# A windowed-attention layer: the scores in 32x32 tiles of TensorE, one exponential per pair of heads, and new orders on the engines

### Which function is being tuned?

```
corr = einsum('bhid,bhjd->bhij', g, g) / (|g_i| |g_j| + 1e-8)     # g = x Wg^T + bg
corr = (corr * m + 1) / 2                    # m: j <= i and j >= i - 128
denom = mean_j(corr) + 0.5
fitness = 1 / (denom * sum_i(1 / denom))
attn = softmax(where(m, corr * fitness_i, -1e10))
x = layernorm(x + (attn @ v) Wo^T + bo)
# feed forward: every operand of its three products is rounded to FP4, blockwise
scale = max(max|xb| / 6, 1e-12); q = grid(|xb / scale|) * sign * scale
h = silu(xq Wg_q^T) * (xq Wu_q^T);  x = layernorm(x + hq Wd_q^T)
```

### What was edited?

- `scores` cuts each head's band into tiles of 32 keys. For each group of 32 keys it computes only the 160 (or, in the second block of keys, 128 down to 32) queries that can see one of them. The mask is added in the same tiles on the three 32 x 32 squares at the band's edges, after the scores. The places outside are filled with the mask's value once, by VectorE, before the first step.
- `exps` takes both heads of a pair, in two of the three banks, in one activation; the next pair's scores wait for that activation.
- Rounding h to the grid: ScalarE computes the step (an absolute value with scale and offset), GpSimd's h/scale gets the opposite sign, and VectorE does two passes per half in place of four.
- On VectorE the quantizing of x stands ahead of the low parts of A, and the gene sizes of t+3 go earlier; on GpSimd the three Newton steps stand together and the passes over h later; on ScalarE one copy of the values and the seventh pair's exponential stand after the copies of the genes and values.

```diff
 ZS = 256.0
...
+        def pair_banks(x, p):
+
+            return ((0, 1), (0, 2), (1, 2))[(PAIRS * x + p) % 3]
+
...
-                    rstd(t - 2, mv1, ve1, rstd1, nm1, nb1, s_ln1, 5 * (t - 2) + 5, s_rs1)
+                    newton(t + 2)
                 if live(t + 1):
 
                     pool.wait_ge(s_fit, 8 * (t + 1) + 8)
...
-                    h_over_scale(t - 3, 0)
+                if live(t - 2) and t != B + 1:
+                    rstd(t - 2, mv1, ve1, rstd1, nm1, nb1, s_ln1, 5 * (t - 2) + 5, s_rs1)
                 if live(t + 2):
...
-                for k in range(2):
-                    hd = 2 * p + k
-                    act.wait_ge(s_sc, H * x + hd + 1)
-                    act.activation(Pm[:, group % PR, hd % 4, :], S[:, (H * x + hd) % 3, 0:SCW],
-                                   ACT.Exp, scale=1.0 / ZS).then_inc(s_exp, 1)
+                b0, b1 = pair_banks(x, p)
+                act.wait_ge(s_sc, PAIRS * x + p + 1)
+                act.activation(Pm[:, group % PR, 2 * (p % 2):2 * (p % 2) + 2, :], S[:, b0:b1 + 1:b1 - b0, 0:SCW],
+                               ACT.Exp, scale=1.0 / ZS).then_inc(s_exp, 1)
 
...
+            def step_of_h(x, k):
+
+                if x == 0 and k == 0:
+                    act.wait_ge(s_off, 1)
+                act.wait_ge(s_hn, NT * x + k + 1)
+                act.activation(hu[:, k], hn[:, k], ACT.Abs, bias=off[:, :], scale=STEP).then_inc(s_hu, 1)
...
                 exps(t, 4)
+                if live(t - 3):
+                    step_of_h(t - 3, 0)
                 if live(t + 1):
                     act.wait_ge(s_B, t + 2)
                     act.activation(BT[:, (t + 1) % 2].rearrange("p c t -> p (c t)"), WB16, ACT.Copy).then_inc(s_BT, 1)
+                if live(t - 3):
+                    step_of_h(t - 3, 1)
 
...
-                    values_out(t, 0)
-
-                exps(t, 6)
                 if t == -1:
+                    act.wait_ge(s_far, 3 * (P // KG - 1))
...
                     pe.wait_ge(s_BT, x + 1)
-                need(pe, s_exp, H * x + 2 * p - 1)
-                pair = [(2 * p + k, (H * x + 2 * p + k) % 3) for k in range(2)]
-                for hd, bank in pair:
-                    pe.matmul(S[:, bank, 0:SCW], ident16[:, :], mask16[:, :], start=True, stop=False)
-                for kt, (q0, q1) in enumerate(((0, T), (T, SCW))):
+                need(pe, s_exp, PAIRS * x + p)
+                pair = [(2 * p + k, pair_banks(x, p)[k]) for k in range(2)]
+                for kt in range(NT):
                     for hd, bank in pair:
                         r, c = 32 * (hd % 4), hd // 4
-                        i = pe.matmul(S[:, bank, q0:q1], AT[r:r + 32, x % 2, c, kt * P:(kt + 1) * P],
-                                      BT[r:r + 32, x % 2, c, T - (q1 - q0):T], start=False, stop=(kt == 1))
-                        if kt == 1:
-                            i.then_inc(s_sc, 1)
+                        for k0 in range(0, P, KG):
+                            at, n = (k0, P + KG) if kt == 0 else (T + k0, P - k0)
+                            q = kt * P + k0
+                            pe.matmul(S[k0:k0 + KG, bank, at:at + n], AT[r:r + 32, x % 2, c, q:q + KG],
+                                      BT[r:r + 32, x % 2, c, q:q + n], start=(kt == 0), stop=False)
+                near = mask16[:, :].rearrange("p (b c) -> p b c", c=P)
+                for n, (hd, bank) in enumerate(pair):
+                    m = 32 * (hd % 4)
+                    for k0 in range(0, P, KG):
+                        i = pe.matmul(S[k0:k0 + KG, bank, 0:SCW].rearrange("p (b c) -> p b c", c=P)[:, :, k0:k0 + KG],
+                                      ident16[m:m + KG, m:m + KG], near[m:m + KG, :, m:m + KG],
+                                      start=False, stop=True)
+                i.then_inc(s_sc, 1)
 
             def values(x, c):
 
@@ -736,7 +762,7 @@
                     pe.wait_ge(s_gvc, x + 1)
                     if x == 0:
                         pe.wait_ge(c_pool, 23)
-                pe.wait_ge(s_exp, H * x + 4 * c + 4)
+                pe.wait_ge(s_exp, PAIRS * x + 2 * c + 2)
                 if c % 2 == 0:
                     need(pe, s_ot, 2 * x + c // 2)
                 for kt, (q0, q1) in enumerate(((0, T), (T, SCW))):
...
+                        dve.memset(S[k0:k0 + KG, :, a:b], MASKED).then_inc(s_far, 1)
             dve.wait_ge(ld_b, 16 * 3)
             dve.wait_ge(c_pool, 1)
             dve.tensor_scalar(bvrep[:, :], onesf[:, :], bvcol[:, 0:1], None, ALU.mult).then_inc(c_dve, 1)
@@ -1105,6 +1135,12 @@
...
+            def low_B(x):
+
+                dve.wait_ge(s_Bhi, x + 1)
+                need(dve, s_B, x)
+                dve.tensor_tensor(B16[:, :, 1:4:2, :], twice(Bf), B16[:, :, 0:3:2, :], ALU.subtract).then_inc(s_Blo, 1)
+
...
             def round_h(x, k, step):
 
 
-                n = 4 * (NT * x + k) + step
                 if step == 0:
-                    dve.wait_ge(s_hn, NT * x + k + 1)
-                    dve.tensor_scalar(hu[:, k].bitcast(I32), hn[:, k].bitcast(I32), 0x7F800000, None,
-                                      ALU.bitwise_and).then_inc(s_hr, 1)
-                    return
-                dve.wait_ge(s_hr, n)
-                if step == 1:
-                    dve.tensor_scalar(hu[:, k], hu[:, k], 1.0, ROUND, ALU.max, ALU.mult).then_inc(s_hr, 1)
-                elif step == 2:
+                    dve.wait_ge(s_hu, NT * x + k + 1)
                     need(dve, s_hq, NT * (x - 1) + k + 1)
-                    dve.tensor_tensor(hm[:, k], hn[:, k], hu[:, k], ALU.add).then_inc(s_hr, 1)
+                    op = ALU.add
                 else:
-                    dve.tensor_tensor(hm[:, k], hm[:, k], hu[:, k], ALU.subtract).then_inc(s_hr, 1)
+                    dve.wait_ge(s_hr, 2 * (NT * x + k) + 1)
+                    op = ALU.subtract
+                dve.scalar_tensor_tensor(out=hm[:, k], in0=hu[:, k], scalar=ROUND, in1=hm[:, k] if step else hn[:, k],
+                                         op0=ALU.max, op1=op).then_inc(s_hr, 1)
 
...
                     ln_aggr(t - 4, s_ln2, st2, mv2)
 
+                if t < 0 and live(t + 1):
+                    low_B(t + 1)
                 if live(t - 3):
                     gate(t - 3, 1)
                     up(t - 3, 1)
-
-                if live(t - 3):
-                    h_scale(t - 3, 0)
-                if live(t + 1):
-                    dve.wait_ge(s_Bhi, t + 2)
-                    need(dve, s_B, t + 1)
-                    dve.tensor_tensor(B16[:, :, 1:4:2, :], twice(Bf), B16[:, :, 0:3:2, :], ALU.subtract).then_inc(s_Blo, 1)
-                if live(t - 3):
-                    h_scale(t - 3, 1)
                 if live(t + 2):
 
                     dve.wait_ge(s_rn, 12 * (t + 2) + 12)
                     dve.wait_ge(s_gvc, t + 3)
                     need(dve, s_Alo, t + 2)
+                    need(dve, s_fit, 8 * (t + 2))
                     dve.tensor_tensor(gh[:, :, :],
                                       gv[:, (t + 2) % GVR, :, 0:H, 0:HD].rearrange("p n h d -> p n h d"),
                                       bc(rn[:, :], HD), ALU.mult).then_inc(s_gh, 1)
@@ -1242,94 +1267,88 @@
                     for k in range(3):
                         gene_size(1, k)
                 if live(t - 3):
+                    h_scale(t - 3, 0)
+                if t >= 0 and live(t + 1):
+                    low_B(t + 1)
+                if live(t - 3):
+                    h_scale(t - 3, 1)
                     h_scale(t - 3, 2)
-                if t == B:
+
+                if live(t - 2) and t < B:
+                    for step in range(4):
+                        quant_x(t - 2, step)
...
+                if live(t - 1):
                     dve.wait_ge(s_ob, t)
                     o = WA[:, 0:NT * H * OW].rearrange("p (q e) -> p q e", e=OW)
                     dve.reciprocal(orec[:, :], o[:, :, HD]).then_inc(s_on, 1)
+                if live(t - 2) and t < B:
+                    quant_x(t - 2, 4)
+                if live(t - 1):
                     dve.wait_ge(s_on, t)
                     need(dve, s_aT, t - 1)
                     dve.tensor_tensor(attn[:, :, :], o[:, :, 0:HD], bc(orec[:, :], HD), ALU.mult).then_inc(s_attn, 1)
-                if live(t - 2) and t != B + 1:
-                    quant_x(t - 2, 0)
-                    quant_x(t - 2, 1)
-                    quant_x(t - 2, 2)
-
-                if live(t - 1) and t < B:
-                    dve.wait_ge(s_ob, t)
-                    o = WA[:, 0:NT * H * OW].rearrange("p (q e) -> p q e", e=OW)
-                    dve.reciprocal(orec[:, :], o[:, :, HD]).then_inc(s_on, 1)
-                if live(t - 2) and t != B + 1:
-                    quant_x(t - 2, 3)
-                if live(t - 1) and t < B:
-                    dve.wait_ge(s_on, t)
-                    need(dve, s_aT, t - 1)
```

(123 more changed lines are left out.)

### What does the profiler show before the change?

The page is one execution under the profiler, slowest core; times in us unless marked ns, Lnnn a source line. Parts: engine busy times, 40 slices in busy tenths (PEclk is TensorE's granted clock), DMA queues, the critical chain, the costliest instruction groups (busy, mean ns, idle before and its releaser), DMA issues.

```text
span 387.0 us, 8906 instructions
## 1 busy us (share of the span) xinstructions
PE 329.3 (85%) x2964; PEld 196.2 (51%) x2964; DVE 285.6 (74%) x820; ACT 223.8 (58%) x499; POOL 188.2 (49%) x466
## 2 busy tenths in 40 slices
PE   6368878798899999999999999999998999967542
PEld 4234444454455565655565555555554556635331
DVE  1535356667879797979797979797979798886751
ACT  2034564566667776767676767777776777513210
POOL 7754033507274747374737373737373333541441
PEclk9999998899999999999999999999999999985655
DMA  4001000000010101010101010100000000000000
GB/s 117 27 1 29 14 2 3 27 2 29 0 30 3 42 1 42 0 46 1 42 0 45 1 43 2 43 0 30 3 30 0 29 3 27 15 0 14 15 14 19
DMA packets 12405, 7.64 MB, mean 20 GB/s; under 512 B 1026, under 2 KB 12356, under 8 KB 12356
## 3 DMA queue, kind: packets, MB, share of 16 engines
q1 hardware_dynamic: 12356, 7.03, 6.4%
HBM read 4.93 MB, written 2.10 MB: 18 GB/s over the span
## 4 chain that ended last, share of the span: by engine, by line
PE 30%; DVE 23%; POOL 20%; issue 17%; ACT 8%; POOLq 0%; ACTq 0%; DVEq 0%
PE OT L745 6%; PE S L722 5%; PE WA L871 4%; POOL nt L463 4%; PE S L726 3%; ACT Pm L561 3%; POOL rstd L496 3%; POOL nt L465 3%; POOL rn L470 3%; POOL nt L468 2%; DVE A L1274 2%; POOL B L510 2%; DVE xn L1166 2%; PE WB L784 2%; DVE h L1118 2%
## 5 line engine op out<-in xcount | busy, mean ns | idle before, releaser
L561 ACT ACTIVATE Pm<-S 128x384 f32<-128x384 f32 x256 | 111.7, 490 | 64.0 <-PE S L726 63.9
L722 PE MATMUL S<-mask,ident 128*128 128x384 f16 x256 | 65.8, 340 | 10.0 <-ACT Pm L561 7.8
L745 PE MATMUL OT<-Pm,gv 128*32 128x256 f32 (+1 forms) x1024 | 56.8, 341 | 0.0
L487 POOL TENSOR_TENSOR hq<-hm,hs 128x352 f32<-128x352 f32 x32 | 25.2, 789 | 63.8 <-DVE hm L1136 63.6
L726 PE MATMUL S<-BT,AT 32*128 32x256 f16 (+1 forms) x512 | 44.3, 252 | 0.0
L745 PEld LDWEIGHTS OT<-Pm,gv 128*32 128x32 f32 x1024 | 27.2, 111 | 21.4 <-issue 6.0
L726 PEld LDWEIGHTS S<-BT,AT 32*128 32x128 f16 x512 | 14.4, 93 | 43.0 <-issue 43.0
L722 PEld LDWEIGHTS S<-mask,ident 128*128 128x128 f16 x256 | 18.9, 99 | 33.7 <-issue 14.8
L840 PE MATMUL WD<-wdT,hqT 128*128 128x128 f32 (+1 forms) x192 | 29.5, 311 | 1.5 <-ACT hqT L614 1.5
L840 PEld LDWEIGHTS WD<-wdT,hqT 128*128 128x128 f32 (+1 forms) x192 | 26.3, 217 | 4.1 <-ACT hqT L614 2.2
L1112 DVE SCALAR_TENSOR_TENSOR hh<-th,WC 128x352 f32<-128x352 f32 x29 | 15.0, 518 | 17.7 <-ACT th L585 17.6
(11 more groups left out here) (160 smaller groups left out, 724.4 us busy)
## 6 DMA issues: line engine op xcount, KB each, us to landing
xT<-x_turned_dram SPq DMA_DIRECT2D x16, 128.0 KB, 2.2
x_res<-x_dram SPq DMA_DIRECT2D x16, 128.0 KB, 2.1
out_dram<-yo SPq DMA_DIRECT2D x16, 128.0 KB, 2.1
wf<-w_down_dram SPq DMA_DIRECT2D x1, 176.0 KB, 2.6
wgv<-wgv_dram SPq DMA_DIRECT2D x1, 128.0 KB
wf<-w_gate_dram SPq DMA_DIRECT2D x1, 128.0 KB, 2.2
wf<-w_up_dram SPq DMA_DIRECT2D x1, 128.0 KB, 2.2
woT<-wo_dram SPq DMA_DIRECT2D x1, 64.0 KB
```

What stands on the lines that cost most here:

```text
L487: pool.tensor_tensor(b3(hq[:, k, 0:I]), b3(hm[:, k]), bc(hs[:, k], QB), ALU.mult).then_inc(s_hq, 1)
L561: act.activation(Pm[:, group % PR, hd % 4, :], S[:, (H * x + hd) % 3, 0:SCW], ACT.Exp, scale=1.0 / ZS).then_inc(s_exp, 1)
L722: pe.matmul(S[:, bank, 0:SCW], ident16[:, :], mask16[:, :], start=True, stop=False)
L745: i = pe.matmul(OT[VP * g:VP * (g + 1), T - (q1 - q0):T], gv_flat[:, at:at + VP], Pm[:, (GROUPS * x + c) % PR, g, q0:q1], start=(kt == 0 a ...
```

### How long did it take before?

| what | before |
|---|---|
| time, median of 3 runs (lowest to highest) | 390.52 us (386.58 to 390.61) |
| time of the profiled execution | 388.84 us |
| its span, from the first to the last instruction | 387.0 us |
| busy share TensorE / VectorE / ScalarE / GpSimd | 85% / 74% / 58% / 49% |
| TensorE busy from 130 to 310 us | 173.08 of 180 us |
| VectorE, ScalarE, GpSimd busy from 130 to 310 us | 153.52, 128.78, 99.83 us |
| mean granted TensorE clock, whole span / 130 to 310 us / 350 to 387 us | 0.944 / 1.00 / 0.55 |
| one step of the pipeline (start of one mask matmul at 200.76, the same one at 219.98 us) | 19.2 us |

### What did the forecast say?

The prediction took TensorE, busy 173.08 of 180 us in the steady stretch, to bound the kernel. From 390.5 us it took 32 for the scores and 7 for the xm wait, and gave back 10: 361 us, range 340 to 386.

### What happened to the run time?

New time over old: 0.951, so faster.

| what | before | after |
|---|---|---|
| time, median (lowest to highest, 4 runs each) | 390.27 us (386.58 to 390.61) | 369.96 us (369.74 to 370.85) |
| ratio, 95% interval | | 0.951 (0.946 to 0.957) |
| time of the profiled execution / its span | 388.84 / 387.0 us | 369.97 / 368.1 us |
| TensorE busy, whole span | 329.3 us | 290.5 us |
| VectorE busy, whole span | 285.6 us | 266.5 us |

The kernel became 4.9% faster. A pair of heads takes far less of TensorE than before. The timeline of TensorE after the change shows a pair, as the earlier trace rows did: start, us, what.

The account below looks back on a forecast made before the run.

Parts of the forecast that it names:

- A pair of heads in 0.45 us: TensorE's mask and score matmuls: tiles cut a pair from 0.70 to an estimated 0.45 us, saving 0.25 x 128 = 32 us.
- The rival: TensorE's scores: small matmuls bound by their number, 24 x 49 ns = 1.19 us per pair, near 446 us; slower 0.12.
- The wait for xm mostly goes: TensorE's wait for VectorE's xm, 3.8 us in the steady stretch, about 7 us over sixteen items, should mostly go.
- What TensorE saves is worth nearly its full size until another engine takes over: Steady stretch, 130 to 310 us: TensorE busy 173.08 of 180 us, so savings in the scores count almost fully.
- 10 us given back because scores wait for the exponentials of a whole pair: TensorE waits until both heads are done, as two consecutive pairs share a bank: 10 us given back.
- The shorter rounding was counted only as help for xm: VectorE loses four of eight rounding passes and quantizes earlier, helping remove the xm wait of about 7 us.
- The sum: Whole kernel: 390.5 - 32 (scores) - 7 (wait for xm) + 10 (waiting for both heads) = 361 us.

### Why was the prediction right, and where its parts were wrong?

The forecast was 361 us (340 to 386), faster with a chance of 0.83; 369.96 us was measured. Direction and range held. The main cause of the outcome is the tiled scores together with the shorter VectorE work. The tiles cut TensorE's time per pair from 0.70 to 0.28 us; the rounding moved in part to ScalarE took 23 us of work off VectorE (four passes 17.2 + 11.4 + 16.6 + 16.8 us, two now 22.4 + 16.6); and the steady step fell from 19.3 to 17.4 us. Ten such steps make the gain, 19 us; a filling 5 us longer and an end 5 us shorter cancel. Neither does it alone: the tiles in an otherwise unchanged kernel gave 400.7 us, tiles and new orders with the old rounding 403.3 us, and the change without the tiles 383.0 us.

- **A pair of heads in 0.45 us: right in kind, too cautious.** The forecast took 336 columns for each of the pair's eight tiles, at the rate of the mask matmuls before (0.19 us), as the floor, and 49 ns for each of 24 matmuls (1.19 us) as the ceiling. Measured were 0.28 us for 24 matmuls and 24 weight loads. The term is 0.42 x 128 = 54 us in place of 32. The rival, that ceiling with a time near 446 us, falls by the same measurement. The Trainium skill, "TensorEngine Tiling (Array Packing)", "Key Properties", says that tiles run weight loads and matmuls independently and in parallel; the trace agrees for the matmuls, whose 8 x 336 = 2688 columns would take 1.5 us one after the other at the mask matmuls' rate (768 in 0.43 us). The Trainium skill, same page, "Instruction Overhead", gives about 60 cycles per matmul, by which 24 in a row would take an estimated 0.60 us at 2.4 GHz; the measured 0.28 us decides.
- **The wait for xm mostly goes: right.** TensorE's wait for the quantized x from VectorE (xm) fell from 3.8 to 0.2 us in 180. But it was taken for a mere loss of 7 us, while it showed what set the step: TensorE waited 0.38 us in each step for a loop through ScalarE, GpSimd, VectorE and a few of its own matmuls, and was itself only that much short of the limit. The tiles alone turned that wait into 2.48 us per step; with that loop shortened and the scores as before, TensorE's work set a step of 18.8 us.
- **What TensorE saves is worth nearly its full size until another engine takes over: the step that failed.** TensorE's 96% of busy time (173.08 of 180 us) was read as the limit, but the loop already was, so other engines took over at once. Of 0.42 x 8 = 3.4 us saved per step, and 0.38 us of xm, the step gained 1.9. After the change a loop through VectorE, GpSimd and ScalarE sets it, and TensorE waits 0.89 us per step for a reciprocal that VectorE computes. With one microsecond of rounding left out of VectorE's program per step the step fell to 16.5 us and the time to 356.6 (350.8 to 359.4).
- **10 us given back because scores wait for the exponentials of a whole pair: wrong cause and size.** These waits exist (7.8 us in the 180), but with single exponentials the step stayed at 17.4 us. Some 41 us were given back (54 + 7 - 20). The profile shows two places for them: TensorE's waits in the steady steps (8.4 us in the 180 for VectorE's reciprocal, beside the 7.8) and a filling that became 5 us slower.
- **The shorter rounding was counted only as help for xm.** It is a condition of the gain: with the tiles and the old rounding the kernel took 403.3 us, slower than before.
- **TensorE's clock stood in no term.** Where TensorE had waited 2.4 to 2.5 us in a step, its granted clock was 0.50 in the next microseconds, and the jobs behind the wait took nearly twice as long (0.86 to 1.54 us); by the rows, about 1.6 us per step were lost so in the two kernels that became slower, the tiles alone and the tiles with the old rounding. While the pipeline fills, the changed kernel ran at 0.50 from 50 to 60 us; with 24 idle matmuls put into its waits there, the clock stayed at 1.00 in that stretch and the time fell to 361.7 us. The Trainium skill, "TensorE: Matmul & The Clock Gate", "What's actually happening", has the two levels of 1.2 and 2.4 GHz and lets activity set the level; the rows agree.

The sum came within 9 us of the result by luck, because two errors cancelled: the saving was 22 us too small, and what was given back 31 us too small.

Not separated: which of the new orders on VectorE, GpSimd and ScalarE are needed beside the shorter rounding, and the share of the clock in the loss of the two slower kernels, which is read from their traces and was not run.

### What carries over to other kernels?

A short wait of the busiest engine that comes back in every step, here 0.38 us, says that a loop through other engines already sets the step: a saving on the busy engine is lost, but for the part that lies in the loop, unless the loop is shortened too. So look for what closes the loop and change both at once, and undo each part alone before judging it. A saving on TensorE that only becomes waiting can make a kernel slower, because the clock falls in the wait and the work behind it pays; read the granted clock of the stretch after every long wait, above all where the pipeline fills, and compare it with how long the same matmuls take elsewhere.

### What did the runs show of the hardware?

- 24 matmuls of 32x32 tiles and their 24 weight loads passed in 0.28 us, 12 ns per pair of instructions, at the full clock.
- One exponential of 768 columns took 808 ns, two of 384 columns 2 x 490 = 980 ns.
- After waits of 2.4 to 2.5 us TensorE was at the lower clock in every steady step of two kernels; in the changed kernel's steady steps, with waits of up to 1.2 us, the clock stayed at 1.00. While its pipeline fills it fell to 0.50 at about 50 us, after waits of 1.05 and 1.03 us ahead of two of the pairs. Adding 24 matmuls whose results nobody uses made the kernel 8 us faster.
